# Identity matmuls on TensorE ahead of the first three transposes, in a pre-layernorm attention and ternary FFN block on 8 cores

## The chip, the cores and the metric

The kernel runs as one program on the 8 cores of one Trainium2 chip, four cores to a die. The cores exchange nothing: each computes its own rows of the output from its own copy of the inputs. The metric is the device time of the slowest core in microseconds (us), taken as the median over runs.

## The reference

```python
def reference(x, Wq, bq, Wk, bk, Wv, bv, Wo, bo, w_gate, w_up, w_down):   # x: 4 x 512 x 512, f32
    x = x + attention(layernorm(x))        # 32 heads of 16, causal softmax, then @ Wo.T + bo
    x = x + ffn(layernorm(x))              # down(gate(x) * up(x)), inner width 1376
    return x
# each FFN weight is made ternary: scale = mean(|w|); q = round(clip(w / (scale + 1e-5), -1, 1)); q * scale
```

## The kernel before

Two cores share a batch of 512 rows. Both compute keys and values for all 512 rows. Each takes 256 rows (every second one) as its own queries and outputs. All attention matmuls are float32 and appear in the profile as two matmul records each, each with a weight load of its own (PEld). A transpose on TensorE appears as one record.

The stage that this case is about is the start. Every engine has its own program:

- **SyncE (SP)** issues the DMAs in a fixed order: the four 128-row tiles of x into `xa`, then the first 128 columns of Wk and Wq (`wk0`, `wq0`), the column constants, Wv, its bias, the rest of Wk and Wq, the gate and up weights, and then, once all four tiles have been transposed, Wo and what follows.
- **GpSimd (POOL)** builds constants, first among them the 128x128 identity `ident` (L361, L363), and computes the reciprocal square root of the variance of each tile (L356).
- **VectorE (DVE)** takes the statistics of each tile of x as it lands (L661, L542, L544) and normalises the tile in place (L665).
- **TensorE (PE)** waits for `ident`, and then for each tile n = 0, 1, 2 it waits for the normalised tile and transposes its four 128x128 pieces into PSUM bank 4 + n (`x_transposed`, L737). After tile 2 it does half of the first unit of keys (`keys(0, 0, c)`, L764, two matmuls), then tile 3's transposes, the other half of that unit (two matmuls), and the first unit of queries (`queries(0, c)`, L751, four matmuls). From there a written-out order, `PE_ORDER`, sets the rest of its program: keys (L764), values (L775), row maxima (L788), scores (L803), weighted sums (L816), output projection (L833), gate and up (L854), down (L867).
- **ScalarE (ACT)** copies each transposed tile from PSUM to `xT` (L514). The first keys need tiles 0 and 1 of `xT`, the first queries need all four.

PSUM banks come from a list, `PE_BANKS`. Bank 3 has its first user in the first unit of values of the second half, which stands in TensorE's program behind everything described above.

Of the kernel before, what the change touches and what calls it, by code (L numbers as in the profile page):

```python
# [11 lines left out]
P = 128  # L12
# [33 lines left out]
HF = D // HALVES  # L46
PROBS = (2, 3)
XT_BANK = 4
ROUND = 1.5 * 2.0 ** 23

RAW = ([(0, c, 1, P, I) for c in range(NC)] + [(1, c, 1, P, I) for c in range(NC)]
# [94 lines left out]
def preln_block(nc, xk, cols, wk0, wq0, wk, wq, wv, bv, wo, bo, wg, wu, wd, out):  # L146
    ctx = ExitStack()
    with ctx:
        def sb(name, shape, dt, where=ctx):
            return where.enter_context(nc.sbuf_tensor(name, shape, dt))  # L150
# [23 lines left out]
        ident = sb("ident", [P, P], F32)  # L174
# [10 lines left out]
        def region(first, then):  # L185
            with ExitStack() as early:
                a = [sb(*x, early) for x in first]
            with ExitStack() as late:
                b = [sb(*x, late) for x in then]
            size = max(sum(4 * x.shape[1] * x.shape[2] for x in a), 0)  # L190
            return a, b, size

        def hold(name, nbytes):
# [13 lines left out]
        early_probs, late, n = region(  # L207
            [(f"probs0_{s}", [P, QH, HOME[0]], F32) for s in range(PROBS[0])],
            [("x2n", [P, QT, D], F32)] + [(f"{x}{s}", [P, 2, P], F32) for x in ("gate_s", "inter") for s in range(2)])
# [4 lines left out]
        ps = ctx.enter_context(nc.psum_tensor("ps", [P, 8, 512], F32))  # L214
# [96 lines left out]
        def raw(n):  # L311
            m, c, k, rows, _ = RAW[n]
            return (wg_sb, wu_sb, wd_sb)[m][0:rows, c:c + k, :], (tg, tu, td)[m][0:rows, c:c + k, :]
# [37 lines left out]
        def _(g):  # L351
# [6 lines left out]
            def constants():  # L358
                pool.memset(minus_half[:], -0.5).then_inc(half_ready, 1)
                pool.memset(minus_round[:], -ROUND).then_inc(half_ready, 1)  # L360
                pool.memset(ident[:], 0.0).then_inc(ident_ready, 1)  # L361
# [29 lines left out]
            def mask(qt, t, n):  # L391
                g.wait_ge(exp_done[qt], PAIRS * t + n + 1)
                load = probs[qt][t % PROBS[qt]][:, 2 * n:2 * n + 2, :]
                parts = [load.rearrange("p h (s c) -> p (h s) c", c=P)[:, :, 0:DIAG]] if qt == 0 else \
                    [load[:, :, at:at + DIAG] for _, at, _, _ in SEGS[1][2:]]
                for part in parts:
                    pool.affine_select(out=part, in_=part, compare_op=ALU.is_ge, fill=0.0, base=SHARE - 1,  # L397
                                       pattern=[[0, part.shape[1]], [SHARE, DIAG]],
                                       channel_multiplier=-1).then_inc(probs_masked[qt], 1)
# [7 lines left out]
            def rounded(n, h):  # L407
# [3 lines left out]
                part = raw(n)[0].rearrange("p k n -> p (k n)")[:, I // 2 * h:I // 2 * (h + 1)]  # L411
                pool.tensor_scalar(part, part, winv[:, m:m + 1], ROUND, ALU.mult, ALU.add).then_inc(round_ready, 1)

            def rounded_down(n):
                g.wait_ge(thr_step, THR_STEPS[2])
                part = raw(n)[0]
                pool.tensor_scalar(part, part, winv[0:part.shape[0], 2:3], ROUND, ALU.mult, ALU.add).then_inc(round_down_ready, 1)

# [30 lines left out]
        def _(a):  # L449
# [62 lines left out]
            for n in range(NT):  # L512
                a.wait_ge(xT_ps, n + 1)
                act.activation(xT[:, :, P * n:P * n + P], ps[:, XT_BANK + n, :].rearrange("p (c t) -> p c t", c=NC),  # L514
                               ACT.Copy).then_inc(xT_ready, 1)
# [177 lines left out]
        def _(pe):  # L693
            mm = nc.tensor.matmul
# [32 lines left out]
            def open_bank(u, g=0):  # L727
# [3 lines left out]
                    released(*USERS[bank][at - 1])  # L731
                return bank

            def x_transposed(n):
                pe.wait_ge(xn_ready, n + 1)
                for c in range(NC):
                    i = nc.tensor.transpose(ps[:, XT_BANK + n, P * c:P * c + P], xa[:, n, P * c:P * c + P], ident[:])  # L737
                i.then_inc(xT_ps, 1)
# [134 lines left out]
                    "wsum": weight_sums, "wo": output_projection, "x2": x2_transposed, "gu": gate_up, "dn": down}  # L873
            pe.wait_ge(ident_ready, 2)
            for n in range(NT - 1):
                x_transposed(n)
            for c in range(NC // 2):
                keys(0, 0, c)
            x_transposed(NT - 1)
            for c in range(NC // 2, NC):  # L880
                keys(0, 0, c)
# [57 lines left out]
```

## Time and profile before

| | |
|---|---|
| time before, median of 3 runs (range) | 142.48 us (142.28 to 142.95) |
| the profiled execution's own time | 143.7 us |
| its span, slowest core (core 5) | 141.3 us |
| spans of the 8 cores | 138.2 to 141.3 us |
| TensorE busy on core 5 | 125.8 us, 89% of the span |
| VectorE, ScalarE, GpSimd busy | 79.2, 80.2, 57.3 us |

The span runs from the first to the last instruction of a core. The profiled execution took 143.7 us for a span of 141.3 us, so 2.4 us lie outside it. "PEclk" in the profile is the share of full speed that the chip granted to TensorE. TensorE runs at 2.4 GHz or at 1.2 GHz, and where a whole stretch stands at 0.50 it is the lower. Where the profile says 1.00 from the very start, the durations of equal instructions have to tell which of the two levels was in force.

### The profile page before, as it was taken

The page shows a single profiled execution, that of the slowest core. Times are in us where ns is not written, and L with a number is a line of the kernel's source. Part 1 is how long each engine was busy: PE and PEld are TensorE (multiplying, and loading weights), DVE is VectorE, ACT ScalarE, POOL GpSimd, SP SyncE. Part 2 cuts the span into 40 slices and gives each one's busy share as a digit, 9 for nine tenths or more (in the row PEclk, how much of TensorE's full clock was granted, in tenths as well). Part 3 has the DMA queues.
Part 4 walks back from the last instruction along what each step waited for, and adds up shares of the span by engine and source line. Part 5 has one row for each costly group of instructions (what it writes and reads, how often), then busy time and mean ns, then how long its engine had stood idle before and what let it go on. Part 6 is the DMA issues. An engine that isn't in the chain of part 4 may idle for free.

```text
span 141.3 us, 3952 instructions; the slowest of 8 cores (138.2 to 141.3 us)
## 1 busy us (share of the span) xinstructions
PE 125.8 (89%) x1536; PEld 93.4 (66%) x1536; DVE 79.2 (56%) x257; ACT 80.2 (57%) x138; POOL 57.3 (41%) x115
## 2 busy tenths in 40 slices
PE   0179997999999999959879997999999999999992
PEld 0148874576777685736455554879978766599981
DVE  0880235753455986759982996796276265432221
ACT  4033202089899998689876878726957603224320
POOL 7540000320099969563795016315564321203320
PEclk9999998999999999999977999999999999999999
DMA  4999999999999930000000000000000000010002
GB/s 117 202 306 294 357 327 344 284 285 312 321 269 306 343 125 2 5 0 0 5 2 0 5 0 0 5 0 5 5 5 0 5 0 0 5 74 5 2 0 74
DMA packets 5601, 15.52 MB, mean 110 GB/s; under 512 B 624, under 2 KB 880, under 8 KB 5456
## 3 DMA queue, kind: packets, MB, share of 16 engines
q1 hardware_dynamic: 5584, 15.28, 35.2%
q8 instruction: 12, 0.20, 0.6%
q14 instruction: 5, 0.04, 0.1%
HBM read 14.76 MB, written 0.52 MB: 108 GB/s over the span
## 4 chain that ended last, share of the span: by engine, by line
PE 82%; DVE 8%; issue 4%; DMA 3%; ACT 1%; SPq 1%; DVEq 0%
PE ps L854 14%; PE ps L764 13%; PE ps L775 10%; PE ps L788 10%; PE ps L803 8%; PE ps L867 7%; PE ps L816 7%; PE ps L751 5%; PE ps L833 4%; DMA xa<-in_xk 3%; DVE ps L563 3%; PE ps L795 1%; PE ps L737 1%; DVE stats L661 1%; PE ps L841 1%
## 5 line engine op out<-in xcount | busy, mean ns | idle before, releaser
L563 DVE CUSTOM_DVE_ANT_0 ps<-ps,future 128x256 f32<-128x256 f32 (+1 forms) x64 | 33.8, 590 | 14.2 <-PE ps L788 14.2
L464 ACT ACTIVATE probs<-ps 128x384 f32<-128x384 f32 (+1 forms) x32 | 20.9, 702 | 13.6 <-PE ps L803 13.5
L397 POOL TENSOR_SCALAR_AFFINE_SELECT probs<-probs 128x128 f32<-128x128 f32 (+1 forms) x48 | 15.2, 339 | 27.8 <-ACT probs L464 27.6
L764 PE MATMUL ps<-xT,wk_sb 128*128 128x256 f32 x64 | 20.9, 443 | 0.0
L775 PE MATMUL ps<-wv_sb,xT 128*128 128x256 f32 x64 | 18.4, 399 | 0.0
L803 PEld LDWEIGHTS ps<-q_sb,k_sb 32*128 32x128 f32 x384 | 12.5, 186 | 7.2 <-issue 5.6
L788 PE MATMUL ps<-k_sb,q_sb 32*128 32x256 f32 (+1 forms) x128 | 15.2, 544 | 1.9 <-DVE mx L563 0.7
L803 PE MATMUL ps<-q_sb,k_sb 32*128 32x128 f32 (+1 forms) x384 | 14.3, 277 | 2.7 <-issue 1.0
L764 PEld LDWEIGHTS ps<-xT,wk_sb 128*128 128x128 f32 x64 | 12.7, 217 | 4.7 <-issue 2.8
L775 PEld LDWEIGHTS ps<-wv_sb,xT 128*128 128x128 f32 x64 | 11.4, 193 | 3.7 <-issue 1.9
L423 POOL TENSOR_TENSOR il<-inter,ih 128x256 f16<-128x256 f32 (+1 forms) x12 | 7.5, 629 | 15.2 <-ACT ih L508 15.2
L456 ACT ACTIVATE k_sb<-ps,columns 128x256 f32<-128x256 f32 x16 | 8.2, 563 | 9.1 <-PE ps L764 9.1
L816 PEld LDWEIGHTS ps<-probs,v_aug 128*32 128x32 f32 x384 | 9.8, 111 | 4.3 <-issue 2.8
L816 PE MATMUL ps<-probs,v_aug 128*32 128x128 f32 (+1 forms) x384 | 11.8, 263 | 0.6 <-DVE mx L563 0.4
L854 PE MATMUL ps<-x2h,tg 128*128 128x128 f16 (+1 forms) x88 | 12.2, 219 | 0.0
L854 PE MATMUL ps<-x2h,tu 128*128 128x128 f16 (+1 forms) x88 | 12.2, 219 | 0.0
L854 PE MATMUL ps<-x2l,tu 128*128 128x128 f16 (+1 forms) x88 | 12.2, 219 | 0.0
L854 PE MATMUL ps<-x2l,tg 128*128 128x128 f16 (+1 forms) x88 | 12.2, 219 | 0.0
L503 ACT ACTIVATE gate_s<-ps 128x256 f32<-128x256 f32 (+1 forms) x12 | 4.4, 366 | 13.0 <-PE ps L854 12.7
L737 PE MATMUL ps<-ident,xa 128*128 128x128 f32 x16 | 4.4, 429 | 7.5 <-DVE xa L665 7.5
L648 DVE TENSOR_TENSOR inter<-ps,gate_s 128x256 f32<-128x256 f32 (+1 forms) x12 | 4.8, 401 | 11.0 <-ACT gate_s L503 11.0
L788 PEld LDWEIGHTS ps<-k_sb,q_sb 32*128 32x128 f32 x128 | 5.4, 192 | 7.0 <-issue 6.7
(80 smaller groups left out, 241.8 us busy)
## 6 DMA issues: line engine op xcount, KB each, us to landing
wg_sb<-in_wg SPq DMA_DIRECT2D x4, 688.0 KB, 17.2
wu_sb<-in_wu SPq DMA_DIRECT2D x4, 688.0 KB, 25.0
wd_sb<-in_wd SPq DMA_DIRECT2D x5, 512.0 KB, 16.3
xa<-in_xk SPq DMA_DIRECT2D x4, 256.0 KB, 4.2
wv_sb<-in_wv SPq DMA_DIRECT2D x1, 1024.0 KB, 9.3
wo_sb<-in_wo SPq DMA_DIRECT2D x1, 1024.0 KB, 27.2
wk_sb<-in_wk SPq DMA_DIRECT2D x1, 768.0 KB, 11.8
wq_sb<-in_wq SPq DMA_DIRECT2D x1, 768.0 KB, 13.3
```

The source lines that it names most:

```text
L397: pool.affine_select(out=part, in_=part, compare_op=ALU.is_ge, fill=0.0, base=SHARE - 1, pattern=[[0, part.shape[1]], [SHARE, DIAG]], chan ...
L423: pool.tensor_tensor(il[0:m, n:n + k, part], inter[u % 2][0:m, 0:k, :], ih[0:m, n:n + k, part], ALU.subtract).then_inc(il_ready, 1)
L456: act.activation(k_sb[:, 2 * blk + e, part], unit_bank(("kK"[half], blk))[:, 0:LQ], ACT.Identity, bias=col(f"k{e}{blk}"), scale=col(rows)) ...
L464: act.activation(probs[qt][t % PROBS[qt]][:, 2 * n:2 * n + 2, 0:SCOLS[qt]], ps[:, bank:bank + 2, 0:SCOLS[qt]], ACT.Exp, scale=HD ** -0.5). ...
L563: dve.tensor_tensor_reduce(out=part, in0=part, in1=future[:, lo:L], scale=1.0, scalar=NEG, op0=ALU.add, op1=ALU.max, accum_out=mx[e][:, qt ...
L764: i = mm(unit_bank(("kK"[half], n))[:, 0:LQ], qk_weight(wk0_sb, wk_sb, n, c), xT[:, c, LQ * half:LQ * half + LQ], start=(c == 0), stop=(c ...
L775: i = mm(unit_bank(("vV"[late], n))[:, 0:HF], xT[:, c, at:at + P], wv_sb[:, c, HF * half:HF * (half + 1)], start=(c == 0), stop=(c == NC - 1))
L788: i = mm(ps[:, banks[g], 0:cols], q_sb[rows, t, queries_of(qt)], k_sb[rows, t, 0:cols], start=True, stop=True, tile_position=(32 * g, 0))
L803: i = mm(ps[:, banks[g], at:at + cols], k_sb[rows, t, P * kb:P * kb + P], q_sb[rows, t, P * qt + lo:P * qt + P], start=True, stop=True, ti ...
L816: i = mm(ps[32 * h:32 * h + 32, bank, lo:P], v_aug[:, kb, QH * blk + h, HD * e:HD * e + 2 * HD], probs[qt][t % PROBS[qt]][:, h, at:at + cols],
L854: i = mm(ps[0:m, bank, P * j:P * j + P], w[:, c, rows], x[:, c, queries_of(tt)], start=(c == 0 and x is x2h), stop=(c == NC - 1 and x is x2l))
L867: i = mm(unit_bank(u)[:, 0:cols], part[0:m, c, queries_of(tt)], td[0:m, c, at:at + cols], start=(c == 0 and part is ih), stop=(c == NI - 1 ...
```

## The change

A helper `keep_busy(n)` multiplies the identity by itself n times (float32, 128 columns) and writes the product to PSUM bank 3, where nothing reads it. It is called ahead of the transposes of tiles 0, 1 and 2, with 13, 3 and 3 matmuls. Nothing waits for these matmuls, and they wait only for `ident`, as the transposes already did.

```diff
+FIRST_FILL = (13, 3, 3)
+FILL_BANK = 3
...
+            def keep_busy(n):
+
+                for _ in range(n):
+                    mm(ps[:, FILL_BANK, 0:P], ident[:], ident[:], start=True, stop=True)
+
...
             pe.wait_ge(ident_ready, 2)
             for n in range(NT - 1):
+                keep_busy(FIRST_FILL[n])
                 x_transposed(n)
```

TensorE's program at its start, before the change. `ps` is PSUM, `ident` the identity, `xa` the normalised x, `wk_sb` and `wq_sb` the first columns of Wk and Wq:

```order
L737 MATMUL ps<-ident,xa 128x128 x12
L764 MATMUL ps<-xT,wk_sb 128x256 x2
L737 MATMUL ps<-ident,xa 128x128 x4
L764 MATMUL ps<-xT,wk_sb 128x256 x2
L751 MATMUL ps<-xT,wq_sb 128x256 x4
```

The same place after the change, where the lines of the changed file are numbered 7 higher:

```order
L739 MATMUL ps<-ident 128x128 x13
L744 MATMUL ps<-ident,xa 128x128 x4
L739 MATMUL ps<-ident 128x128 x3
L744 MATMUL ps<-ident,xa 128x128 x4
L739 MATMUL ps<-ident 128x128 x3
L744 MATMUL ps<-ident,xa 128x128 x4
L771 MATMUL ps<-xT,wk_sb 128x256 x2
L744 MATMUL ps<-ident,xa 128x128 x4
L771 MATMUL ps<-xT,wk_sb 128x256 x2
L758 MATMUL ps<-xT,wq_sb 128x256 x4
```

Nineteen matmuls are new, and everything else stands in its old order. The other engines' programs and the DMA queue are as before.

## Rows read from the trace of the kernel before

**Rows 1.** Spans and mean granted TensorE clock of four of the cores.
```profile
core 0: 138.2 us, clock 1.000
...
core 2: 139.1 us, clock 1.000
...
core 4: 139.1 us, clock 0.992
core 5: 141.3 us, clock 0.980
```

**Rows 2.** Page, chain that ended last, core 5, shares by engine.
```profile
PE 82%; DVE 8%; issue 4%; DMA 3%; ACT 1%; SPq 1%; DVEq 0%
```

**Rows 3.** Chain of core 5: start us, length us, what (x records).
```profile
9.66 1.11 PE ps L737 x4
10.77 1.71 PE ps L764 x4
12.48 0.85 PE ps L737 x4
13.33 1.56 PE ps L764 x4
14.89 1.81 PE ps L751 x8
```

**Rows 4.** Chain of core 0, the same places.
```profile
9.62 1.12 PE ps L737 x4
...
12.40 0.44 PE ps L737 x4
12.83 0.87 PE ps L764 x4
```

**Rows 5.** Timeline of PE, core 5: start, busy, instructions (x records), idle before.
```profile
6.46 1.09 PE L737 MATMUL ps<-ident,xa 128*128 128x128 f32 x4 [6.46 <-DVE xa L665]
8.20 1.12 PE L737 MATMUL ps<-ident,xa 128*128 128x128 f32 x4 [0.65 <-DVE xa L665]
```

**Rows 6.** Timelines of POOL, DVE and ACT, core 5: start, busy, instruction.
```profile
1.29 0.29 POOL L363 TENSOR_SCALAR_AFFINE_SELECT ident<-ident 128x128 f32<-128x128 f32 x1 [0.24 <-POOL ident L361]
...
10.04 0.55 DVE L665 TENSOR_SCALAR xa<-xa,mv,rstd 128x512 f32<-128x512 f32 x1 [0.44 <-POOL rstd L356]
...
10.81 0.60 ACT L514 ACTIVATE xT<-ps 128x512 f32<-128x512 f32 x1 [0.86 <-PE ps L737]
```

**Rows 7.** Timelines of PE, first queries, on cores 0, 2, 4 in turn.
```profile
13.61 2.05 PE L751 MATMUL ps<-xT,wq_sb 128*128 128x256 f32 x8
14.52 1.98 PE L751 MATMUL ps<-xT,wq_sb 128*128 128x256 f32 x8
13.92 2.05 PE L751 MATMUL ps<-xT,wq_sb 128*128 128x256 f32 x8
```

**Rows 8.** Timeline of PE, tile 2's transposes, on core 4.
```profile
10.03 1.11 PE L737 MATMUL ps<-ident,xa 128*128 128x128 f32 x4 [0.35 <-DVE xa L665]
```

**Rows 9.** Windows of core 5: stretch, length, busy (x instructions) by engine, PEclk, DMA.
```profile
20.00:22.00 2.00, 2.00 (x14) 1.23 (x6) 1.50 (x8) 0.23 (x1) 0.00 (x0) 0.81 0.95 341
...
71.00:72.00 1.00, 0.02 (x3) 0.05 (x3) 0.88 (x3) 0.95 (x1) 1.00 (x2) 1.00 0.00 0
...
74.00:75.00 1.00, 1.00 (x4) 0.76 (x3) 0.00 (x0) 1.00 (x2) 1.00 (x4) 0.50 0.00 0
```

**Rows 10.** Timeline of the DMA queue, core 5: start of issue, issue time.
```profile
4.05 0.43 SPq L331 DMA_DIRECT2D wv_sb<-in_wv  x1
...
8.85 5.81 SPq L326 DMA_DIRECT2D wu_sb<-in_wu  x4
```

**Rows 11.** DMA issues, core 5: size, us from issue to landing (median).
```profile
wu_sb<-in_wu SPq DMA_DIRECT2D x4, 688.0 KB, 25.0
...
wv_sb<-in_wv SPq DMA_DIRECT2D x1, 1024.0 KB, 9.3
```

**Rows 12.** Timeline of ACT, core 5, first reading of the up weights.
```profile
39.15 1.35 ACT L480 ACTIVATE junk<-wu_sb 128x1376 f16<-128x1376 f32 x1
```

## The prediction

> **What bounds the kernel now.** I read the cores first. They don't wait for each other, so the slowest sets the time, and the spans lie close together with one core above the rest [rows 1]. The chain that ended last is TensorE's for 82% [rows 2]. A change that only moves TensorE's work is therefore worth what it moves at the end of that chain, if nothing else takes over.
>
> The chain of core 5 at the start is the place of the change [rows 3]. From 9.66 us, when tile 2 is normalised, TensorE works without a pause: tile 2's transposes, two key matmuls (four records), tile 3's transposes, two more key matmuls, then the queries at 14.89. The same work stands in core 0's chain at other durations [rows 4]. There tile 3's four transposes take 0.44 us where core 5's take 0.85, and four key records take 0.87 where core 5's take 1.56 and 1.71. Twice the time for equal instructions is the difference between TensorE's two levels, 2.4 and 1.2 GHz. So TensorE begins at the low level, although the granted clock reads 1.00 there. On core 0 it is at the high level by 12.40, 2.8 us after its unbroken work began at 9.62. On core 5 that comes late in the key records that start at 13.33, and at any rate by 14.89, 5.2 us after 9.66 (the eight query records, 1.81 us, are close to twice 0.87).
>
> Next: does a late start reach the end? The queries begin at 13.61 on core 0 and 14.52 on core 2 [rows 7], and the spans are 138.2 and 139.1 [rows 1]. Span less start is 124.6 us both times: 0.9 us of delay at the start is 0.9 us at the end. On core 4 it is 125.2, and on core 5 (start 14.73 in the timeline, 14.89 in the chain) about 126.5. Core 5 has a stretch at a clock of 0.81 from 20 us on and another at 0.50, the low level, around 74 us [rows 9]. Those two belong to other places of the program.
>
> **The change, part by part.** It removes nothing. It adds 19 matmuls, 38 records, on TensorE alone. Two questions decide their worth: how long they take, and whether they lift the clock.
>
> *Price of one.* No such matmul is in the trace. The nearest rows are the transposes: one record each, 128 columns, float32, also with a weight load of its own. Four take 0.85 us at the low level [rows 3] and 0.44 at the high one [rows 4], so a record is 0.21 or 0.11 us. A fill matmul is two records: 0.43 us low, 0.22 high. I take these. From below, weight loads that were partly shared could make it cheaper, and then the fill would end sooner, with a longer gap before tile 0. From above I take the whole busy time of a group that stands alone, 1.09 us for four [rows 5], 0.27 a record, 0.55 a fill matmul.
>
> *When they run.* `ident` is ready at 1.29 + 0.29 = 1.58 us [rows 6]. Tile 0's transposes begin at 6.46 [rows 5], and until then TensorE is idle. Thirteen at the low level take 13 x 0.43 = 5.5 us and end at 7.1. If the clock rises after 2.8 us, as on core 0, seven have run low and six run high and they end at about 5.8. If it rises after 5.2 us, as on core 5, they end at about 7.0. Tile 0's transposes then run at 7.0 to 7.4 in place of 6.46 to 7.55, and three more fill matmuls (0.66) end by 8.1. Tile 1 is ready at 8.20. Its transposes (0.44) and three fills (0.66) end at 9.3, and tile 2 is ready at 9.66. So the cover is the wait for VectorE, and nothing on the path is pushed. At 0.55 us a fill matmul and a late rise, the fills end at about 7.8, tile 0 at 8.2, the next fills at 9.0, tile 1 at 9.5, the last fills at 10.3: tile 2 would be 0.6 us late. That is the upper bound of the price.
>
> *What it gives.* From tile 2 to the queries everything runs high: 0.44 + 0.87 + 0.44 + 0.87 = 2.62 us from the rows of core 0. Tile 3 is normalised at 10.04 + 0.55 = 10.59 [rows 6], before it is wanted at 9.66 + 1.31 = 10.97. ScalarE copies its transpose in 0.60 us [rows 6] while the last two key matmuls (0.87) run, so the queries hardly wait for it. Before, core 5 took 1.11 + 1.71 + 0.85 + 1.56 = 5.23 us [rows 3]. Its gain is 2.6 us. Core 0 took 12.83 + 0.87 - 9.62 = 4.08 us [rows 4] and gains 1.5. Core 4's tile 2 starts at 10.03 [rows 8], so its queries would start at 12.65, where they stood at 13.92 in the timeline (about 14.0 in the chain's count): 1.4 us. Core 2, whose queries began at 14.52, should gain about 2.3 if its tile 2 came when core 5's did.
>
> *What the new start could run into.* The first values would begin 2.6 us behind the queries (eight query records 1.8, four key records 0.87), at 12.3 + 2.7 = 15.0. Wv lands at 4.05 + 9.3 = 13.4 [rows 10, 11]. The first up weights land at about 8.85 + 25.0 = 33.9 [rows 10, 11], and ScalarE first reads them at 39.15 [rows 12], then 36.5. Both keep over 1.5 us of slack. The DMA queue's own order and VectorE's, ScalarE's and GpSimd's work at the start don't move.
>
> *A rule against it.* The fills between the tiles are short and the transposes between them are matmuls of another kind. What the rows show of transposes is their speed alone: tile 3's on core 0 run at the high level [rows 4], amid key matmuls. The Trainium skill (TensorE: Matmul & The Clock Gate, Part 4: PE-mode transpose) says that transposes don't count as activity for the clock in the way matmuls do. By that rule TensorE looks emptier between tile 0 and tile 2 than its busy time says, and the raised clock could drop again. If the rule told, the sum would be 0 in place of about -2; it is the first rival below.
>
> **The sum.** The profiled execution, 143.7 us with core 5 at 141.3, would become 141.3 - 2.6 = 138.7, with cores 0, 2 and 4 at 136.7, 136.8 and 137.7. The median run, 142.48, is lower: less the 2.4 us outside the span, its slowest core spanned about 140.1. That core is not known. As a late riser it gains up to 2.6, as an early one with a low stretch elsewhere about 1.4. I take the middle, 2.0: **140.5 us**. The bounds are 142.48 - 2.6 = 139.9 and 142.48 - 1.4 + 0.6 (the dear fill) = 141.7.
>
> **The rivals.**
>
> *The clock falls back between the fills.* The gaps after the change are at most 0.7 us ahead of tile 0 (5.8 to 6.46), 0.6 ahead of tile 1 and 0.4 ahead of tile 2. On core 5 a stretch of 1 us with 0.02 us of TensorE work, at 71 to 72, was followed by the low level, seen at 74 [rows 9]. So a gap not much longer than these can be followed by a fall. Against it: the fills halve these gaps. If all cores fell, TensorE would start at tile 2 as before: 142.5. If one of eight fell, the slowest core would keep its old time and the kernel gain little, 141.5 to 142.3. Chance 0.10.
>
> *The gain is absorbed later.* A transfer or VectorE would have to hold the path. The constant 124.6 us on cores 0 and 2 speaks against it for the first 0.9 us, the slack above for the rest. It gives about 142.2. Chance 0.04.
>
> *The fills don't lift the clock at all, and push tile 2: slower.* The identity is nearly all zeros, and no row shows what such work does to the clock. At the low level the queue in front of tile 2 is 19 x 0.43 + 8 x 0.213 = 9.9 us from 1.58, so tile 2 starts at 11.4 to 11.5 in place of 9.66, 1.8 us late, with the old low start behind it: 142.48 + 1.8 = 144.3. The room is 9.66 - 1.58 = 8.1 us. It decides from the point at which the clock rises later than about 7.9 us (6.3 us low plus half of the remaining 3.6 makes 8.1); each further us costs 0.5. Chance 0.06, with 0.01 more for a reduced clock (0.81, rows 9) that comes earlier and costs more than it does now.
>
> **How the numbers follow.** The forecast has 0.79. A measurement of this kernel can tell about 0.5%, 0.7 us, from no change. The forecast lies wholly below 141.8, so faster is 0.79; the first two rivals make same 0.14, the last slower 0.07. The likeliest case's own range is 139.7 to 141.6. To reach 8 in 10 the range takes in the cases in which single cores fall back, up to 142.3, and on the low side 139.6, in case the slowest core was one with the full gain and a little luck.
>
> **What would show it.** In the changed profile tile 3's transposes should take about 0.44 us and tile 2's too, on all cores; the queries should start at 12.2 to 12.7 on all eight, against 13.6 to 14.7; the fills should turn from 0.43 to 0.22 us apiece before tile 0; tile 2's transposes should still be released by VectorE at about 9.7 and not follow a fill directly; and span less start of the queries should stay at 124.6 where the clock is full. It is wrong if tile 2's transposes start behind the fills, if key matmuls after tile 2 still take 0.8 us, or if the queries start early and the end doesn't move.

## The result and the profile after

The changed kernel takes 141.50 us at the median of 15 runs (139.53 to 142.33), the kernel before 142.51 us at the median of 15 (141.60 to 143.46). The ratio is 0.9865, with a 95% interval of 0.9834 to 0.9897: 1.3% faster, 1.9 us. The ratio compares only runs in which neither die lagged behind the other, and as part of the lag is here the change's own doing, it shows the change at its best. The two medians are 1.0 us apart, and the means over all 15 runs, 142.62 and 141.16 us, 1.5 us.

Part of this gain doesn't lie in the cores' spans. A run's time less the span of its slowest core is what lies outside the spans. It is 1.8 to 2.0 us in each of the 15 runs of the changed kernel, 1.85 in the mean. For the 15 runs of the kernel before no spans are on record, but in 17 runs of it beside the first experiments it is 2.0 to 3.1 us, 2.6 in the mean. So about 0.7 us of the gain lies outside the spans. No run shows its cause, and the last sections come back to it.

The profiled execution took 142.33 us. Its cores lie far apart:

```profile
core 0: 138.6 us, clock 0.986
core 1: 139.4 us, clock 0.976
core 2: 139.9 us, clock 0.976
core 3: 138.8 us, clock 0.975
core 4: 140.4 us, clock 0.975
core 5: 136.7 us, clock 1.000
core 6: 139.4 us, clock 0.974
core 7: 137.0 us, clock 1.000
```

Cores 5 and 7, at full clock, are 1.2 us and more below the fastest core shown of before [rows 1]. Six others stand at a mean clock of 0.974 to 0.986.

First the start. This is the chain of core 5 after the change (start, length, what), where [rows 3, 4] stood before:

```profile
9.42 0.66 PE ps L744 x4
10.08 0.86 PE ps L771 x4
10.95 0.44 PE ps L744 x4
11.38 0.86 PE ps L771 x4
12.25 1.96 PE ps L758 x8
```

Four key records take 0.86 us both times, and the transposes of tile 3 0.44 us. The queries start 2.83 us after tile 2's transposes; it was 5.23 on core 5 and 4.08 on core 0. The first group shows 0.66 and not 0.44 because its last record's own latency is in it.

The timeline of PE on the same core (start, busy, records, idle before) shows the fills:

```profile
1.63 4.51 PE L739 MATMUL ps<-ident 128*128 128x128 f32 x26 [1.63 <-POOL ident L365]
6.40 0.66 PE L744 MATMUL ps<-ident,xa 128*128 128x128 f32 x4 [0.25 <-DVE xa L667]
6.90 0.83 PE L739 MATMUL ps<-ident 128*128 128x128 f32 x6
7.86 0.66 PE L744 MATMUL ps<-ident,xa 128*128 128x128 f32 x4
8.36 0.83 PE L739 MATMUL ps<-ident 128*128 128x128 f32 x6
9.42 0.66 PE L744 MATMUL ps<-ident,xa 128*128 128x128 f32 x4 [0.23 <-DVE xa L667]
```

The thirteen matmuls, 26 records, take 4.51 us here, less than the 5.5 us of thirteen at the low level: the clock rose on the way. On core 4 they take 5.74 us, all of them low. Tile 2 is still released by VectorE, here 0.23 us after the engine went idle; on all eight cores its transposes start within 0.1 us of the end of VectorE's normalisation. And the stretch at 58 to 74 us of core 4 (windows: length, PE busy and records, granted clock, DMA):

```profile
58.00:60.00 2.00, 1.28 (x25) 1.00 0.00 0
60.00:62.00 2.00, 0.98 (x25) 0.92 0.00 0
62.00:64.00 2.00, 2.00 (x36) 0.50 0.04 8
64.00:66.00 2.00, 2.00 (x18) 0.73 0.00 0
...
70.00:72.00 2.00, 0.95 (x27) 0.98 0.02 4
72.00:74.00 2.00, 2.00 (x19) 0.50 0.00 0
```

TensorE is busy for 2.26 of the 4 us from 58 to 62 us, the clock falls to 1.2 GHz (0.50), and it falls again at about 72. Before, the same kind of fall was there on core 5 at 72.6 us [rows 9] and on no other core of that execution.

The busy time alone doesn't tell which core falls: from 58 to 62 us it is 2.3 to 3.0 us on the cores that fall there, 2.8 to 3.0 on the three that don't, and 2.3 to 3.3 on the eight cores of the kernel before.

So the profile says two things. At the start the change does what it was forecast to do. Later, six of eight cores lose 1.6 to 2.7 us to a low clock: the span less the start of the queries is 124.5 us on core 5 and 124.6 on core 7 (timeline starts 12.16 and 12.39), and 126.2 to 127.3 on the others.

### The profile page after: what moved, and what is told of

The parts are those of the page before. It is cut to its first block, busy times and chain, and to the rows that moved or that the text cites. A ratio compares the mean times of both kernels' runs of the same rounds, so it can differ in the third digit from the quotient of the medians.

```text
span 140.4 us, 4027 instructions; the slowest of 8 cores (136.7 to 140.4 us)
## 1 busy us (share of the span) xinstructions
PE 130.0 (93%) x1574; PEld 98.2 (70%) x1574; DVE 79.3 (56%) x257; ACT 80.3 (57%) x138; POOL 57.2 (41%) x115
## 4 chain that ended last, share of the span: by engine, by line
PE 76%; DVE 11%; issue 4%; DMA 4%; POOL 1%; SPq 1%; DVEq 0%
PE ps L861 14%; PE ps L782 10%; PE ps L771 9%; PE ps L795 9%; PE ps L810 8%; PE ps L823 7%; PE ps L874 7%; PE ps L758 5%; DVE ps L565 4%; DMA xa<-in_xk 4%; PE ps L840 3%; PE ps L802 2%; DVE stats L663 1%; POOL probs L399 1%; DVE mx L565 1%
## 5 line engine op out<-in xcount | busy, mean ns | idle before, releaser
L771 PE MATMUL ps<-xT,wk_sb 128*128 128x256 f32 x64 | 19.1, 412 | 0.0
L771 PEld LDWEIGHTS ps<-xT,wk_sb 128*128 128x128 f32 x64 | 11.6, 198 | 4.4 <-issue 2.8
L823 PE MATMUL ps<-probs,v_aug 128*32 128x128 f32 (+1 forms) x384 | 12.1, 267 | 0.6 <-DVE mx L565 0.4
L861 PE MATMUL ps<-x2h,tg 128*128 128x128 f16 (+1 forms) x88 | 12.2, 220 | 0.0
L861 PE MATMUL ps<-x2l,tu 128*128 128x128 f16 (+1 forms) x88 | 12.2, 219 | 0.0
L861 PE MATMUL ps<-x2h,tu 128*128 128x128 f16 (+1 forms) x88 | 12.2, 219 | 0.0
L861 PE MATMUL ps<-x2l,tg 128*128 128x128 f16 (+1 forms) x88 | 12.2, 219 | 0.0
L505 ACT ACTIVATE gate_s<-ps 128x256 f32<-128x256 f32 (+1 forms) x12 | 4.4, 365 | 13.0 <-PE ps L861 12.7
L758 PE MATMUL ps<-xT,wq_sb 128*128 128x256 f32 x32 | 9.4, 393 | 0.0
## 6 DMA issues: line engine op xcount, KB each, us to landing
wq_sb<-in_wq SPq DMA_DIRECT2D x1, 768.0 KB, 13.5
```

The costliest lines, as they stand in the source:

```text
L758: i = mm(unit_bank(("q", n))[:, 0:LQ], qk_weight(wq0_sb, wq_sb, n, c), xT[:, c, SHARE - 1::SHARE], start=(c == 0), stop=(c == NC - 1))
L771: i = mm(unit_bank(("kK"[half], n))[:, 0:LQ], qk_weight(wk0_sb, wk_sb, n, c), xT[:, c, LQ * half:LQ * half + LQ], start=(c == 0), stop=(c ...
L823: i = mm(ps[32 * h:32 * h + 32, bank, lo:P], v_aug[:, kb, QH * blk + h, HD * e:HD * e + 2 * HD], probs[qt][t % PROBS[qt]][:, h, at:at + cols],
L861: i = mm(ps[0:m, bank, P * j:P * j + P], w[:, c, rows], x[:, c, queries_of(tt)], start=(c == 0 and x is x2h), stop=(c == NC - 1 and x is x2l))
```

## The experiments

I counted over all runs how many cores had a fall. A core's mean clock says it: 0.996 or more is none, 0.983 to 0.993 a short one, and below 0.983 a long one (or two short ones). The table has what the experiments gave. "Clean span" is the mean over the cores with no fall.

| kernel | cores | none | short | long | clean span, us | median, us | ratio (95%) |
|---|---|---|---|---|---|---|---|
| before, beside the first four | 136 | 121 | 14 | 1 | 139.05 | 142.74 | |
| changed, the 15 runs above | 120 | 93 | 10 | 17 | 137.24 | 141.50 | 0.9865 (0.9834 to 0.9897) |
| changed, again | 48 | 37 | 3 | 8 | 137.33 | 141.83 | 0.9857 (0.9784 to 0.9931) |
| fills 13, 0, 0 | 48 | 34 | 10 | 4 | 137.33 | 141.12 | 0.9893 (0.9842 to 0.9943) |
| fills 0, 3, 3 | 96 | 70 | 6 | 20 | 138.43 | 142.96 | 0.9996 (0.9962 to 1.003) |
| transposes as fills | 48 | 38 | 4 | 6 | 137.35 | 141.65 | 0.9894 (0.9834 to 0.9954) |
| before, beside the second four | 184 | 166 | 17 | 1 | 139.32 | 143.20 | |
| changed + four guards | 48 | 48 | 0 | 0 | 137.86 | 140.27 | 0.979 (0.9757 to 0.9823) |
| before + four guards | 96 | 96 | 0 | 0 | 139.52 | 142.23 | 0.9928 (0.9901 to 0.9956) |
| changed + 8 after the queries | 96 | 74 | 7 | 15 | 139.29 | 143.73 | 0.9946 (0.99 to 0.9993) |
| fills 26, 3, 3 | 48 | 46 | 2 | 0 | 139.24 | 141.72 | 0.9889 (0.9853 to 0.9925) |
| changed + two early guards | 48 | 45 | 3 | 0 | 137.52 | 139.81 | 0.977 (0.9721 to 0.9819) |

**The changed kernel again.**

> The changed kernel again, beside the others of this group. In its profile the first queries start at 12.2 to 13.3 us and a core whose clock never falls later spans 124.6 us more, about 137; a core whose clock falls between 58 and 73 us spans 1.5 to 3 us more. Theory A (the falls are chance, as frequent before as after): the gap between the two kernels is the gain at the start, 1.9 us, and the kernel before shows cores at a mean clock under 0.99 about as often. Theory B (the change brings the falls on): the kernel before has fewer such cores, and the gap is smaller than the 1.9 us.

A note on how to read the ratio column from here on: the time outside the spans is 1.8 to 2.0 us in every run of every kernel in this table but the one before, the guards without the fills among them, and 2.6 us in the mean of the runs of the kernel before that the table's ratios use. So each ratio has about 0.5% in it that the cores' spans don't show, and what a change does to TensorE's work is read from the spans.

The clean spans give the gain at the start, 139.05 less 137.33 = 1.7 us. The counts go with theory B. Of the cores of the kernel before, 1 of 136 had a long fall; of the changed one, 8 of 48 here and 17 of 120 in the runs above. Short falls are about equally frequent, 10% and 8%. Runs in which none of the eight cores falls are 7 of 17 before and 4 of 21 after. The slowest core improves from a mean of 140.4 us to 139.4 over both sets of runs (139.8 in this one), so it keeps about 1.0 of the 1.7 us.

**Only the fills ahead of tile 0.**

```diff
-FIRST_FILL = (13, 3, 3)
+FIRST_FILL = (13, 0, 0)
```

> Fills 13, 0, 0: only those ahead of tile 0. If the thirteen raise the clock and the transposes with their gaps don't let it fall again, the queries start as with all nineteen and the time is that of the changed kernel within 0.3 us. If the six later ones are what holds it (the rival), cores lose the clock between tile 0 and tile 2, the key matmuls after tile 2 take 1.6 to 1.9 us for four records and the time is nearer the kernel before, 0.5 to 2 us above the changed kernel.

Seven of eight cores of the profile look like the changed kernel, with queries at 12.1 to 12.9 us. The eighth shows what the later fills are for. Timeline of PE, core 7:

```profile
6.74 0.60 PE L744 MATMUL ps<-ident,xa 128*128 128x128 f32 x4
9.50 1.11 PE L744 MATMUL ps<-ident,xa 128*128 128x128 f32 x4 [2.15 <-DVE xa L667]
10.96 1.12 PE L744 MATMUL ps<-ident,xa 128*128 128x128 f32 x4 [0.35 <-DVE xa L667]
11.87 1.54 PE L771 MATMUL ps<-xT,wk_sb 128*128 128x256 f32 x4
```

Tile 0's transposes are fast (0.60), then TensorE idles for 2.15 us, and tile 1's and 2's transposes take 1.11 and 1.12 us: the clock had risen and fallen again. That is the first rival of the prediction, seen on one core in eight and without the fills that halve such a gap. The wait goes back to tile 2 of x: VectorE takes its statistics before it normalises tile 1, and it was idle for 1.73 us until that tile landed. The core's queries start at 14.62, its span is 139.2 us, and its mean clock of 0.988 makes it a short fall in the table, though the fall is at the start. Ten of 48 cores count as short here, 21% against 8%; how many of them fell at the start is known for the profiled run alone, one of two. In the total it hardly tells: 0.9893, beside 0.9857, with intervals that overlap. The thirteen carry nearly all of the gain.

**Only the fills between the tiles.**

```diff
-FIRST_FILL = (13, 3, 3)
+FIRST_FILL = (0, 3, 3)
```

> Fills 0, 3, 3: only those between the tiles. If the long run before tile 0 is needed, tile 0's transposes run low (1.09 us for four), the fills at 0.43 us push tile 2 by up to 1 us, the clock rises near tile 2, and the sum is within 0.7 us of the kernel before. If three and three suffice (the rival), it is as fast as the changed kernel, 1.4 to 2 us below the kernel before.

No gain, 0.9996. Timeline of PE, core 3:

```profile
7.81 1.48 PE L739 MATMUL ps<-ident 128*128 128x128 f32 x6
9.09 1.06 PE L744 MATMUL ps<-ident,xa 128*128 128x128 f32 x4
9.94 1.48 PE L739 MATMUL ps<-ident 128*128 128x128 f32 x6
11.22 1.02 PE L744 MATMUL ps<-ident,xa 128*128 128x128 f32 x4
12.08 1.03 PE L771 MATMUL ps<-xT,wk_sb 128*128 128x256 f32 x4
```

The fills run low, 1.48 us for three, and tile 2's transposes stand directly behind them at 11.22, still mostly low. The key matmuls at 12.08 run high. The clean spans, 138.43, still keep 0.6 us of gain, but 26 of 96 cores fall later, 20 of them for long.

**Transposes in place of matmuls.**

```diff
                 for _ in range(n):
-                    mm(ps[:, FILL_BANK, 0:P], ident[:], ident[:], start=True, stop=True)
+                    for _ in range(2):
+                        nc.tensor.transpose(ps[:, FILL_BANK, 0:P], ident[:], ident[:])
```

> Each identity matmul is replaced by two transposes of the identity: the same number of records (26, 6, 6), the same columns. If any TensorE work raises the clock, this equals the changed kernel in the start times and in the total. If transposes don't raise it (the rule of the Trainium skill's clock page), the fills stay at 0.21 us a record, end at 7.1 us, tile 2 starts at about 11.4 us in place of 9.7, the keys behind it run low, and the kernel is 1 to 2 us slower than before.

Timeline of PE, core 0:

```profile
1.63 5.81 PE L740 MATMUL ps<-ident 128*128 128x128 f32 x26 [1.63 <-POOL ident L365]
7.24 0.69 PE L745 MATMUL ps<-ident,xa 128*128 128x128 f32 x4
7.77 0.82 PE L740 MATMUL ps<-ident 128*128 128x128 f32 x6
...
10.76 1.03 PE L772 MATMUL ps<-xT,wk_sb 128*128 128x256 f32 x4
```

26 transposes raise the clock like 13 matmuls. They take 5.81 us, the next six take 0.82 us and not 1.28, and the four key records after tile 2 take 1.03 us of busy time, as in the changed kernel. Clean spans are 137.35 us and the ratio is 0.9894. No other TensorE work had run when the clock rose. The Trainium skill (TensorE: Matmul & The Clock Gate, Part 4: PE-mode transpose) says that a transpose doesn't count as activity for the clock in the way a matmul does; for float32 transposes of the identity this run shows otherwise.

**Guards in the later stretch.** Four waits of TensorE between 58 and 71 us are filled with identity matmuls. They are written into a bank that the waiting unit has already been given, and whose contents its own matmuls then overwrite, so they need no bank of their own.

```diff
+GUARD = {("max", 0, 6): (0, 3), ("score", 0, 5): (0, 2), ("max", 1, 2): (0, 3), ("score", 0, 7): (1, 4)}
...
+            def guard(u):
+                g, n = GUARD.get(u, (0, 0))
+                if n:
+                    keep_busy(n, open_bank(u, g))
...
+                guard(("max", qt, t))
                 banks = [open_bank(("max", qt, t), g) for g in range(QH)]
...
+                guard(("score", qt, t))
                 banks = [open_bank(("score", qt, t), g) for g in range(QH)]
```

> The changed kernel with twelve more identity matmuls, in four places between 58 and 71 us where TensorE waits: 3 ahead of the maxima of quad 6 (tile 0), 2 ahead of the scores of quad 5, 3 ahead of the maxima of quad 2 (tile 1), 4 ahead of the scores of quad 7, each into a bank that its unit has already been given. Theory B (the gain is partly given back because the clock falls in that stretch): cores at a mean clock under 0.993 go from 25 to 30% to under 5%, clean spans stay at 137.3, and the slowest of eight is about 138, the kernel about 140, 1.9% below the kernel before. If the idle of those waits isn't what makes the clock fall, the share of such cores stays and the time is that of the changed kernel, 141.5.

No fall in 48 cores, where 11 would have been expected at the changed kernel's rate (38 of 168), and 2.1% faster than before. Windows of core 4, the profile's slowest (138.3 us):

```profile
58.00:60.00 2.00, 1.95 (x32) 1.00 0.00 0
60.00:62.00 2.00, 1.59 (x36) 1.00 0.00 0
```

TensorE's busy time from 58 to 62 us is 3.54 us in place of the changed kernel's 2.26 (3.4 to 3.5 on all eight cores), and the clock stays at 1.00. This shows that the clock doesn't fall without the idle of these waits, and that the falls are what the change gives back: the mean of the slowest core is 138.5 us, 2.2 below the kernel before in this group. The guards themselves cost something: clean spans are 137.86 and not 137.3. The kernel before was 0.27 us slower in this group too, which leaves about 0.3 us for them.

**The guards without the fills.**

```diff
-FIRST_FILL = (13, 3, 3)
+FIRST_FILL = (0, 0, 0)
```

> The same twelve identity matmuls between 58 and 71 us, and none at the start. The start is that of the kernel before, the few falls that it has (15 of 136 cores in the runs beside the first group) go away: the slowest of eight from 140.4 to 140.0, the kernel 0.3% faster than before. The two parts would then not simply add: the guard is worth more where the fills are.

0.7% faster, more than the 0.3% expected. All 96 cores are free of falls, where 18 of 184 had one. But of the 1.07 us between the means, 143.32 and 142.25, only 0.25 lie in the slowest core's span (140.67 and 140.42); the rest, 0.8 us, is the time outside the spans. So the ratios don't simply add, since each contains those 0.8 us. By the slowest core's span the guards alone give 0.25 us, the fills alone 0.6 to 1.0 (140.36 against 139.77 in the group before, and against 139.31 in the 15 runs above), and both together 2.2. The guards are worth more beside the fills, as was expected.

**The changed kernel, brought to the later stretch at the old time.**

```diff
             for c in range(NC):
                 queries(0, c)
+            keep_busy(8)
             for kind, *x in PE_PLAN:
```

> The changed kernel with eight more identity matmuls behind the first queries, 1.7 us at the high level, so that TensorE comes to the stretch at 58 to 73 us at the time of the kernel before. Clean spans 137.3 + 1.7 = 139.0. If the falls come of arriving earlier, they go back to one core in nine, nearly all of the short kind, and the kernel equals the one before, 142.5 to 142.8. If they come of the clock having risen before the work and not during it (so that its rise no longer goes with the core's lateness), one core in four falls as in the changed kernel, a long fall in one of seven, and the kernel is slower than before, about 143.3.

Clean spans are 139.29 us, those of the kernel before (139.32), as intended. The falls stay those of the changed kernel: 22 of 96 cores, 15 of them long. Windows of core 4, where the fall comes at 63.1 us; on core 4 of the changed kernel it was 61.7:

```profile
60.00:62.00 2.00, 1.11 (x24) 1.00 0.00 0
62.00:64.00 2.00, 1.24 (x30) 0.77 0.00 0
64.00:66.00 2.00, 2.00 (x36) 0.50 0.04 8
66.00:68.00 2.00, 2.00 (x11) 0.50 0.00 0
68.00:70.00 2.00, 2.00 (x28) 0.52 0.00 0
```

So it is not the earlier time of arrival. The mean over all runs is 143.33 us, and the kernel before has 143.32. Inside these equal times the slowest core's span is 141.48 us against 140.67, 0.8 us slower as was expected, and the time outside the spans is 0.8 us shorter, which was not.

**Twice the fills ahead of tile 0.**

```diff
-FIRST_FILL = (13, 3, 3)
+FIRST_FILL = (26, 3, 3)
```

> 26 identity matmuls ahead of tile 0 in place of 13. The clock rises as it does now, between 4.8 and 7.4 us; the further thirteen cost 0.22 us each at the high level, 2.8 us, of which the waits for tiles 0, 1 and 2 take up about 1.1. Tile 2's transposes start behind the fills, 0.9 to 2.5 us later than now, clean spans rise from 137.3 to about 139, and the kernel is 0 to 1% slower than the one before. If thirteen were not yet enough for some cores, it would gain instead.

The price came as expected, clean spans of 139.24 us. The total did not: the kernel is 1.1% faster than before. Of the 1.6 us between the means, 0.8 lie in the slowest core's span (140.67 and 139.85), since no core of 48 has a long fall, and 0.8 outside the spans. Timeline of PE, core 4:

```profile
1.63 8.82 PE L739 MATMUL ps<-ident 128*128 128x128 f32 x52 [1.63 <-POOL ident L365]
10.28 0.60 PE L744 MATMUL ps<-ident,xa 128*128 128x128 f32 x4
...
12.50 0.60 PE L744 MATMUL ps<-ident,xa 128*128 128x128 f32 x4
```

The 52 records took 7.59 us on core 0 and 8.82 on core 4, after how early the clock rose, and everything behind them follows without a gap. Here, as in the kernel before, a core whose clock rises late is also late with the rest of its work. In the changed kernel, and in the one with eight fills behind the queries, tile 2's start is set by VectorE and the rise of the clock by something else, so the distance between the two varies.

The traces allow a test of this. Each core's trace has the time at which its clock first changed (4.49 us on core 5 of the profile above, where its fills turn from 0.21 to 0.11 us a record). The table sorts the cores at full clock of the three profiled runs of the changed kernel (8, 8 and 6 cores) by the time from that rise to the start of the queries.

| rise to queries, us | cores | fall that begins near 61 us | single short fall near 70 us |
|---|---|---|---|
| 4.8 to 5.3 | 5 | 0 | 0 |
| 5.9 to 6.4 | 8 | 8 | 0 |
| 6.7 to 7.1 | 4 | 0 | 0 |
| 7.2 to 7.4 | 2 | 0 | 2 |
| 7.6 to 8.3 | 3 | 0 | 0 |

Neither the time of the rise alone (5.8 to 7.1 us on the eight that fell, but also 6.2 and 6.7 on two that did not) nor that of the queries (12.2 to 13.3, and 12.2 to 13.5) sorts them; the distance does. In the kernel before it is 0.1 to 1.7 us on all eight profiled cores, and with 26 fills 7.7 to 9.1: neither comes into the range of the falls. With eight fills behind the queries, which move the later work by 1.7 us, the one core that fell stood at 8.0, and two at 6.0 and 6.2 did not. With fills 0, 3, 3 two cores fell, at 2.5 and 2.9, so there is more than one such distance. The sorting was made after the fact, from a few profiled executions, and no run sets a core's rise by itself. But eight of eight against none of fourteen leaves little room for chance: whether a core falls is decided by when its work comes after the rise of its clock, together with the idle of the waits.

**Which of the guards.** Three kernels ran together: only the first two guards, only the last two, and the changed kernel beside them.

```diff
-GUARD = {("max", 0, 6): (0, 3), ("score", 0, 5): (0, 2), ("max", 1, 2): (0, 3), ("score", 0, 7): (1, 4)}
+GUARD = {("max", 0, 6): (0, 3), ("score", 0, 5): (0, 2)}
```

```diff
-GUARD = {("max", 0, 6): (0, 3), ("score", 0, 5): (0, 2), ("max", 1, 2): (0, 3), ("score", 0, 7): (1, 4)}
+GUARD = {("max", 1, 2): (0, 3), ("score", 0, 7): (1, 4)}
```

> The changed kernel with only the first two of the four guards: 3 identity matmuls ahead of the maxima of quad 6 and 2 ahead of the scores of quad 5, at 58 to 62 us. If the long falls (mean clock of a core under 0.983) all begin in these two waits, none is left, and short falls (0.987) that begin at about 70 us remain, in one core in ten or so: the kernel lies between the guarded one and the changed one, about 140.9 (1.6% below the kernel before).

> The changed kernel with only the last two guards: 3 identity matmuls ahead of the maxima of quad 2 of tile 1 and 4 ahead of the scores of quad 7, at 67 to 71 us. If the long falls begin at 58 to 62 us they stay, in about one core in seven, and the kernel is as slow as the changed one, 141.5; if instead these later waits were what makes the clock fall for long, it is as fast as with all four guards, 140.3.

> The changed kernel once more, so that the kernels with two guards have it beside them on the same chip: 1.4% below the kernel before, with long falls in about one core in seven.

The times of this group can't be used: in every run several cores ran at a mean clock near 0.83 and took 156 us, the kernel before too (160.99 us at the median). The other cores are undisturbed and can be counted:

| kernel | undisturbed cores | none | short | long |
|---|---|---|---|---|
| first two guards | 44 | 39 | 5 | 0 |
| last two guards | 54 | 46 | 7 | 1 |
| changed | 42 | 29 | 4 | 9 |

The first two guards end the long falls, as expected. The last two nearly end them too, which was not. The windows of core 5 with the last two guards show how:

```profile
60.00:62.00 2.00, 1.41 (x24) 0.71 0.03 8
62.00:64.00 2.00, 2.00 (x25) 0.50 0.00 0
64.00:66.00 2.00, 2.00 (x37) 0.94 0.00 0
66.00:68.00 2.00, 2.00 (x23) 1.00 0.00 0
```

The fall still begins at about 61 us, in the unguarded waits, but it is over by about 64, and the core's span is 138.0 us. In the changed kernel the eight falls that began there took three forms. Four lasted to about 68 us, as here on core 0 of the second set of its runs (139.7 us). Three ended after 64 to 65 us and were followed by a second short one from 71 or 72 us, as on core 4 of the profile above. One was short and alone.

```profile
60.00:62.00 2.00, 1.07 (x24) 0.82 0.00 0
62.00:64.00 2.00, 2.00 (x36) 0.50 0.04 8
64.00:66.00 2.00, 2.00 (x15) 0.50 0.00 0
66.00:68.00 2.00, 2.00 (x24) 0.50 0.00 0
```

The last two guards stand just ahead of where the second falls began, and without these the second form leaves a short fall, as on this core 5. That part of the count has a reason. Why the falls that last to 68 us should be gone too, which begin before any of these two guards, I can't say. It may be chance in part: there is one long fall in 54 cores against nine in 42.

**The first two guards, again, for the time.**

> The changed kernel with only the first two guards, again, for its time. In the group before, its undisturbed cores showed no long fall in 44 and 5 short ones, at 138.1 to 139.2 us, with clean spans of 137.3. If that holds, the slowest of eight is about 138.3 and the kernel 1.7 to 2.0% below the kernel before, like the one with four guards. If the two later waits matter for the time, it is 1.4 to 1.6% below.

139.81 us against 143.56 at the median, 2.3% faster than the kernel before and the lowest median of the study. There is no long fall in 48 cores and three short ones. Windows of core 3, its slowest (139.0 us):

```profile
66.00:68.00 2.00, 1.59 (x10) 1.00 0.00 0
68.00:70.00 2.00, 0.97 (x17) 1.00 0.00 0
70.00:72.00 2.00, 1.98 (x34) 0.63 0.01 4
72.00:74.00 2.00, 2.00 (x8) 0.52 0.00 0
```

The short fall that is left begins behind the unguarded waits at 68 to 70 us. Five matmuls in two places do about what twelve in four do (0.977 and 0.979, intervals of +/-0.005 and +/-0.003); they are cheaper in the clean cores (137.52 and 137.86) and leave the rare short fall.

## Why the prediction was right, and where it was not

*TensorE starts at the low level, and a late start reaches the end.* Right. On cores 5 and 7 the span less the start of the queries is 124.5 and 124.6 us, the forecast's 124.6.

*The price of a fill.* 0.43 us low and 0.22 high were taken from the transposes. Thirteen took 5.74 us all low (core 4), 5.5 plus the last record's latency, and three took 0.83 us with that latency, 0.66 without. Both right, as was the choice against the dear bound.

*When the clock rises.* Forecast 4.4 to 6.8 us. On core 5 the 26 records took 4.51 us, so about 15 of them ran at 0.21 and the rest at 0.11, and the trace puts the rise at 4.5. On core 4 it came at 7.1, and in the second set of runs at up to 7.7. A little wider than forecast, without cost, since VectorE still released tile 2 on all eight cores.

*The start of the queries, 12.2 to 12.7 us.* It was 12.15 to 13.27, on five cores inside 12.7. The two latest, cores 2 and 4 (13.27 and 13.11), had tile 2 at 10.53 and 10.38: their tile 2 of x landed later (VectorE's statistics of it start at 7.46 and 7.30, on core 5 at 6.26). The distance from tile 2's transposes to the queries was 2.73 to 2.74 us on all eight in the timeline, against 2.62 forecast. The size was right, and the arrival of x was taken too narrowly from one execution.

*The gain, 2.0 us.* Clean spans went from 139.05 to 137.33, 1.7 us. By the ratio it is 1.9 us, by the medians 1.0. The kernel landed at 141.5, inside the range, 1.0 us above the 140.5 of the sum and at the upper end of the likeliest case's 139.7 to 141.6.

*The time outside the spans.* The sum took 2.4 us of it as before and as after. It measured 2.6 us before and 1.85 after. That the total came near the forecast is in part luck: the slowest core's span gave about 1.0 us where 2.0 were forecast, and some 0.7 us came from this term, which the prediction left as it was. It is not the fills' doing at the start, since the guards without the fills have 1.83 us; the record doesn't show what it is.

*The step that failed* is the sentence that the two stretches of a reduced clock on core 5 "belong to other places of the program", and with it the sum that carried all of the start's gain to the slowest core. They do belong to another place, but the change acts on them. Long falls went from 2 of 320 cores of the kernel before to 25 of 168, each costing such a core 2.4 us and more (139.7 to 140.0 against 137.3). The slowest of eight lost again about half of what the start gave. The experiment with guards shows that this is the missing part: without the falls the slowest core's span gains 2.2 us, where 2.0 were forecast. The times, 140.3 us and with two guards 139.8, also have the shorter time outside the spans in them.

*The rivals.* The clock falling back between the fills was not seen in the changed kernel; it came with a gap of 2.15 us on one core once the later fills were left out. Absorption by a transfer or VectorE was not seen: on the two cores at full clock the whole delay saved at the start is saved at the end. That the identity's zeros don't lift the clock is refuted on every core.

## What to carry to other kernels

Where TensorE waits for its first data, work that nothing waits for can raise its clock before the data come, and it costs nothing as long as another engine still releases the first real work: look in the trace for that release, and for equal instructions that take twice the time. Then look at every later stretch in which TensorE is half idle: a clock that has been raised can be lost there, for several microseconds at a time, and with eight cores the slowest one will mostly be one that lost it (17 of 21 runs of the changed kernel had at least one such core). Count the falls over all cores and runs, because one profile, or a median of the slowest core, hides how many there are. And compare the slowest core's span with the run's time: what lies outside the spans can differ between two kernels too, and is then no merit of the work that was moved.

## What the runs showed of the hardware

- Float32 transposes on TensorE raised the clock as matmuls do: 26 transposes of the identity from 1.63 us, and key matmuls at the high level from 10.8 us.
- A matmul of the identity by itself, nearly all zeros, raised it too.
- A stretch of 4 us (58 to 62) with TensorE busy for 2.3 to 3.0 us of it had a fall on some cores and none on others; with 3.4 to 3.5 us busy, there was none on 48.
- How often the clock falls there depends on what happened 50 us before: 1% of cores with long falls before the change, 15% after it, with the same instructions in the stretch, and 16% when the arrival was moved back to its old time. In the changed kernel the cores that fell near 61 us were those whose queries began 5.9 to 6.4 us after the rise of the clock, eight of eight, and none of the fourteen others.
- The time outside the cores' spans was 1.8 to 2.0 us in all runs of all changed kernels, and 2.6 us in the mean in the kernel before.
- The granted clock in the profile reads 1.00 at the very start, where the durations say 1.2 GHz.
